# Moving the hand-overs of one shared PSUM bank in a fused attention, expert and state-space kernel

## The edit

The users of the shared bank start at slots 1, 5, 9, 13, ... of each sequence's 48. ScalarE's copies stay one slot behind the product (with the product in its new slot), and come ahead of the exponential of that slot instead of behind it; VectorE's low parts of the projections come two slots behind instead of one. The token-major latents become item 2 and the first query group item 1. The reciprocals are spread over three slots, the normalization comes one slot later, and the output product runs group by group, each waiting for its own group's normalization.

```diff
+        TOK = 2
+        GROUP_OF = {1: 0, 3: 1, 4: 2, 5: 3}
...
-            return b * LO_ITEMS + (item if item < 2 else item - 1)
+            return b * LO_ITEMS + (item + 1 if item < TOK else item)
...
                     pe.wait_ge(s["neg_cp"], (b - 1) * G + 2)
+                pe.wait_ge(s["q_lo"], lo_done(b, 0))
+            elif item == TOK:
+                if b:
+                    pe.wait_ge(s["neg_cp"], (b - 1) * G + 3)
                 else:
-                    pe.wait_ge(s["q_lo"], 1)
-            elif item == 2:
-                pe.wait_ge(s["q_hi"], b * A_ITEMS + 2)
-            elif item == 3 and b:
-                pe.wait_ge(s["neg_cp"], (b - 1) * G + 3)
-            elif item == 4 and b:
-                pe.wait_ge(s["neg_cp"], b * G)
-            elif item == 5:
-                pe.wait_ge(s["neg_cp"], b * G + 1)
-            if item > 1:
-                pe.wait_ge(s["q_lo"], lo_done(b, item))
+                    pe.wait_ge(s["q_lo"], lo_done(0, 1))
+            elif item == 3:
+                pe.wait_ge(s["q_hi"], b * A_ITEMS + 3)
+            elif item == 4:
+                pe.wait_ge(s["q_lo"], lo_done(b, 3))
+                if b:
+                    pe.wait_ge(s["neg_cp"], b * G)
+            else:
+                pe.wait_ge(s["q_lo"], lo_done(b, 4))
             if item == 0:
...
                            wkv_l[:, 0:3, :].rearrange("p r c -> p (r c)"), xh[0][:, :], xl[0][:, :])
-            elif item == 1:
+            elif item == TOK:
                 for t in range(QT):
...
             else:
-                c = slice((item - 2) * P, (item - 1) * P)
+                g = GROUP_OF[item]
+                c = slice(g * P, (g + 1) * P)
                 last = mm3(pe, ln_bank[:, :], wq_h[:, c], wq_l[:, c], xh[0][:, :], xl[0][:, :])
...
                 act.activation(r_h[64:96, :], ln_bank[64:96, :], ACT.Copy).then_inc(s["q_hi"], 1)
-            elif item == 1:
+            elif item == TOK:
                 if b > 1:
...
             else:
-                g = item - 2
+                g = GROUP_OF[item]
                 if b or g:
...
-        def proj_sync(sp, b, g):
-            sp.wait_ge(s["q_lo"], lo_done(b, g + 3))
+        def proj_sync(sp, b, item):
+            g = GROUP_OF[item]
+            sp.wait_ge(s["q_lo"], lo_done(b, item))
             if b:
...
             pe.wait_ge(s["mx_step"], 2 * i + 2)
+            if i:
+                pe.wait_ge(s["neg_cp"], i)
             if g == 0:
                 pe.wait_ge(s["q_lo"], lo_done(b, 5))
-            elif b == SEQS - 1:
-                pe.wait_ge(s["q_lo"], lo_done(b, 6))
-            elif g == 1:
+            elif b + 1 < SEQS and g == 1:
+                pe.wait_ge(s["q_lo"], lo_done(b + 1, 0))
+            elif b + 1 < SEQS and g == 3:
+                pe.wait_ge(s["q_lo"], lo_done(b + 1, 3))
+            elif b + 1 < SEQS:
                 pe.wait_ge(s["q_lo"], lo_done(b + 1, 1))
-            else:
-                pe.wait_ge(s["q_lo"], lo_done(b + 1, g + 1))
             if g >= 2 and b:
                 pe.wait_ge(s["x_done"], b)
-            if i:
-                pe.wait_ge(s["neg_cp"], i)
             for t in range(QT):
...
-        def inverse_vector(dve, b, half):
+        def inverse_vector(dve, b, tiles):
             dve.wait_ge(s["rs_mm"], (b + 1) * G)
-            for c in (2 * half, 2 * half + 1):
+            for c in tiles:
                 dve.reciprocal(xn[:, c, :], bank[6][:, c * P:(c + 1) * P]).then_inc(s["r_step"], 1)
...
-        def out_tensor(pe, b, tiles):
-            if 0 in tiles:
-                pe.wait_ge(s["y_norm"], (b + 1) * G)
+        def out_tensor(pe, b, groups):
+            if 0 in groups:
                 pe.wait_ge(s["neg_cp"], min((b + 1) * G + 2, GROUPS))
                 if b + 2 < SEQS:
-                    pe.wait_ge(s["q_lo"], lo_done(b + 2, 3))
-            for t in tiles:
-                for g in range(G):
+                    pe.wait_ge(s["q_lo"], lo_done(b + 2, 1))
+            for g in groups:
+                pe.wait_ge(s["y_norm"], b * G + g + 1)
+                for t in range(QT):
                     last = pe.matmul(ln_bank[:, t * P:(t + 1) * P], y_n[:, g, t * P:(t + 1) * P], wvo[:, g, :],
-                                     start=(g == 0), stop=(g == G - 1))
-            if QT - 1 in tiles:
+                                     start=(g == 0 and t == 0), stop=(g == G - 1), skip_group_check=True)
+            if G - 1 in groups:
                 last.then_inc(s["o_mm"], 1)
...
         PAIR_AT = (24, 30)
-        SUM_AT, PV_AT, Y_AT = 34, 36, 39
-        PROJ_AT = {4: (0, 4), 16: (0, 5), 22: (1, 0), 27: (1, 1), 29: (1, 2), 40: (1, 3)}
-        LN_AT = {"stats": 6, "rstd": 9, "norm": 13, "turn": 19, "hi": 20, "lo": 21}
-        INV_AT, INV_HI, INV_LO, SPREAD_AT, NORM_AT, OUT_AT = 72, 74, 75, 76, 77, 81
+        SUM_AT, PV_AT, Y_AT = 34, (36, 38, 39), 40
+        PROJ_AT = {5: (0, 4), 9: (0, 5), 21: (1, 0), 29: (1, 1), 41: (1, 2), 45: (1, 3)}
+        LN_AT = {"stats": 4, "rstd": 7, "norm": 12, "turn": 17, "hi": 18, "lo": 19}
+        INV_AT = {72: (0,), 73: (1,), 74: (2, 3)}
+        INV_HI, INV_LO, SPREAD_AT, NORM_AT, OUT_AT = 75, 76, 77, 78, 81
         TAIL = OUT_AT + 4 - UPS
...
                     sums_tensor(pe, i, 2)
-                for d, tiles in enumerate(([(0, 0)], [(1, 640)], [(2, 1024), (3, 512)])):
-                    if (i := of_group(n, PV_AT + d)) is not None:
+                for at, tiles in zip(PV_AT, ([(0, 0)], [(1, 640)], [(2, 1024), (3, 512)])):
+                    if (i := of_group(n, at)) is not None:
                         values_tensor(pe, i, tiles)
...
                 if (b := ln_at(n, "turn")) is not None:
-                    pe.wait_ge(s["q_lo"], b * LO_ITEMS)
+                    pe.wait_ge(s["neg_cp"], (b - 1) * G + 1)
                     ln_turn_tensor(pe, b)
...
                         spread_tensor(pe, b, g)
-                for d, tiles in enumerate(((0, 1), (2,), (3,))):
+                for d, groups in enumerate(((0, 1), (2,), (3,))):
                     if (b := of_seq(n, OUT_AT + d)) is not None:
-                        out_tensor(pe, b, tiles)
+                        out_tensor(pe, b, groups)
...
         def attn_vector(dve):
-            for item in (0, 2, 3):
+            for item in (0, 1, 3):
                 proj_vector(dve, 0, item)
...
                     max_split_vector(dve, i)
-                if (step := proj_at(n, 1)) is not None and step[1] != 1:
+                if (step := proj_at(n, 2)) is not None and step[1] != TOK:
                     proj_vector(dve, *step)
...
                     ln_lo_vector(dve, b, 0)
-                for half in range(2):
-                    if (b := of_seq(n, INV_AT + half)) is not None:
-                        inverse_vector(dve, b, half)
+                for at, tiles in INV_AT.items():
+                    if (b := of_seq(n, at)) is not None:
+                        inverse_vector(dve, b, tiles)
                 if (b := of_seq(n, INV_LO)) is not None:
...
             for n in range(SLOTS + TAIL):
-                if 0 <= n - LAG < SLOTS:
-                    exp_scalar(act, n - LAG)
                 if (i := of_group(n, NEG_ACT)) is not None:
...
                     inverse_scalar(act, b)
+                if 0 <= n - LAG < SLOTS:
+                    exp_scalar(act, n - LAG)
...
         def attn_sync(sp):
-            for g in range(2):
-                proj_sync(sp, 0, g)
+            for item in (1, 3):
+                proj_sync(sp, 0, item)
             for n in range(SLOTS + TAIL):
...
                     neg_sync(sp, i)
-                if (step := proj_at(n, 2)) is not None and step[1] >= 2:
-                    proj_sync(sp, step[0], step[1] - 2)
+                for item, g in GROUP_OF.items():
+                    if (step := proj_at(n, 9 if g == G - 1 else 3)) is not None and step[1] == item:
+                        proj_sync(sp, *step)
```

## The program it belongs to

```python
def _L0_attn_a_ref(x_bld, Wq, Wkv_down, Wk_up, Wv_up, Wout):   # 16 heads of 64, latent of 32
    q_blhd = jnp.einsum('bld,dhk->blhk', x_bld, Wq)
    latent_bll = jnp.einsum('bld,dc->blc', x_bld, Wkv_down)
    k_blhd = jnp.einsum('blc,chk->blhk', latent_bll, Wk_up)
    v_blhd = jnp.einsum('blc,chk->blhk', latent_bll, Wv_up)
    attn = jnp.einsum('bqhd,bkhd->bhqk', q_blhd, k_blhd) / jnp.sqrt(jnp.asarray(HD, dtype=x_bld.dtype))
    ...
    attn = jax.nn.softmax(jnp.where(mask, attn, neg_inf), axis=-1)
    y_blhd = jnp.einsum('bhqk,bkhd->bqhd', attn, v_blhd)
    return jnp.einsum('bqhd,hdo->bqo', y_blhd, Wout)
...
x = x + _L0_attn_a_ref(_layernorm(x, axis=-1), ...)
```

## The kernel as it stood

| | before |
|---|---|
| median of 3 runs | 3119.74 us |
| profiled execution: its time, its span | 3117.78 us, 3115.9 us |
| mean granted TensorE clock | 0.859 |
| TensorE (PE) busy | 2603.4 us, 84% |
| VectorE (DVE) busy | 1937.4 us, 62% |
| ScalarE (ACT) busy | 1471.5 us, 47% |
| GpSimd (POOL) busy | 1290.9 us, 41% |

### Profiler output for the unedited kernel

The page is one execution under the profiler, slowest core; times in us unless marked ns, Lnnn a source line. Parts: engine busy times, 40 slices in busy tenths (PEclk is TensorE's granted clock), DMA queues, the critical chain, the costliest instruction groups (busy, mean ns, idle before and its releaser), DMA issues.

```text
span 3115.9 us, 62403 instructions
## 1 busy us (share of the span) xinstructions
PE 2603.4 (84%) x21968; PEld 1890.0 (61%) x21968; DVE 1937.4 (62%) x5809; ACT 1471.5 (47%) x2778; POOL 1290.9 (41%) x1816
## 2 busy tenths in 40 slices
PE   3888888888888888888799549999999997897991
PEld 2555555555555555477688436666676665776881
DVE  3565655565656555478566656666666655885666
ACT  1344444444444344356355435555655554663551
POOL 0343433343433333457566622423323321774662
PEclk9898988898989888877599779998998997777996
DMA  6232322222323222011133310000000000112335
GB/s 147 42 45 39 49 36 42 42 44 40 48 39 49 36 39 42 11 52 47 53 86 90 105 48 2 2 2 2 2 2 2 2 2 2 44 47 65 90 89 177
DMA packets 118422, 140.68 MB, mean 45 GB/s; under 512 B 21453, under 2 KB 79954, under 8 KB 118001
## 3 DMA queue, kind: packets, MB, share of 16 engines
q1 hardware_dynamic: 101232, 102.68, 17.6%
q0 software_dynamic: 16896, 34.12, 3.2%
HBM read 45.85 MB, written 40.54 MB: 28 GB/s over the span
## 4 chain that ended last, share of the span: by engine, by line
PE 64%; DVE 19%; ACT 7%; issue 5%; DMA 1%; SPq 1%; POOL 1%; DVEq 1%; ACTq 0%; POOLq 0%
PE psum L448 7%; PE psum L515 6%; PE psum L573 4%; DVE state L1763 3%; PE psum L554 3%; PE psum L1186 3%; PE psum L1560 3%; PE psum L623 3%; DVE psum L457 2%; PE psum L1160 2%; PE psum L1161 2%; PE psum L1162 2%; PE psum L1608 2%; PE psum L306 2%; DVE x_sb L1333 2%
## 5 line engine op out<-in xcount | busy, mean ns | idle before, releaser
L525 ACT ACTIVATE probs_t<-psum 128x512 f32<-128x512 f32 (+1 forms) x768 | 403.6, 528 | 716.0 <-PE psum L515 711.2
L457 DVE CUSTOM_DVE_ANT_0 psum<-psum,causal 128x512 f32<-128x512 f32 (+3 forms) x1024 | 479.2, 513 | 217.8 <-PE psum L448 215.6
L534 POOL TENSOR_SCALAR_AFFINE_SELECT probs_t<-probs_t 128x256 f32<-128x256 f32 x512 | 189.7, 407 | 760.9 <-ACT probs_t L525 760.9
L448 PE MATMUL psum<-ls,qs 96*128 96x512 f32 (+3 forms) x1024 | 367.3, 404 | 148.8 <-DVE mx_raw L457 141.2
L448 PEld LDWEIGHTS psum<-ls,qs 96*128 96x128 f32 x1024 | 210.2, 221 | 384.0 <-DVE mx_raw L457 259.6
L515 PE MATMUL psum<-qs,ls 98*128 98x512 f32 (+3 forms) x1024 | 354.3, 390 | 8.5 <-DMA qs<-neg_row 3.9
L1295 POOL DMA_INDIRECT y_tok<-yb,xb x272 | 267.3, 983 | 177.8 <-issue 128.0
L963 POOL DMA_INDIRECT x_slot<-pay,pos_i x256 | 252.4, 986 | 98.7 <-issue 75.7
L515 PEld LDWEIGHTS psum<-qs,ls 98*128 98x128 f32 x1024 | 226.6, 222 | 51.1 <-DMA qs<-neg_row 16.9
L573 PE MATMUL psum<-probs_t,lat_tok 128*32 128x512 f32 (+3 forms) x2048 | 185.6, 459 | 0.0
L2001 POOL TENSOR_SCALAR dt_r<-dt_v 128x128 f32<-128x128 f32 x16 | 9.2, 578 | 415.5 <-DVE dt_v L1684 415.5
(11 more groups left out here) (334 smaller groups left out, 6917.1 us busy)
## 6 DMA issues: line engine op xcount, KB each, us to landing
qs<-q_h SPq DMA_DIRECT2D x128, 256.0 KB, 6.1
xb<-x_slot SPq DMA_DIRECT2D x272, 66.0 KB
qs<-q_l SPq DMA_DIRECT2D x64, 256.0 KB, 5.7
y<-y_tok SPq DMA_DIRECT2D x32, 512.0 KB, 3.6
y_tok<-yb,xb POOLq DMA_INDIRECT x272
x_sb<-in_x SPq DMA_DIRECT2D x16, 256.0 KB, 5.5
x_slot<-pay,pos_i POOLq DMA_INDIRECT x256, 2.3
out<-x_sb SPq DMA_DIRECT2D x16, 256.0 KB, 2.9
```

What stands on the lines that cost most here:

```text
L448: last = pe.matmul(o[:, at:at + w_q], qs[0:3 * LD, h, qt * P:(qt + 1) * P], ls[b % 2][0:3 * LD, 0:w_q], start=(at == 0), stop=True, skip_g ...
L457: last = dve.tensor_tensor_reduce(out=bank[n % 3][:, at:at + w_q], in0=bank[n % 3][:, at:at + w_q], in1=causal[:, L - w_q:L], scale=1.0, s ...
L525: act.activation(probs_t[:, i % 2, h % HG, UNIT_AT[k]:UNIT_AT[k] + UNIT_COLS[k]], bank[3 + m % 2][:, 0:UNIT_COLS[k]], ACT.Exp).then_inc(s[ ...
L534: last = pool.affine_select(out=p[:, :, at:at + P], in_=p[:, :, at:at + P], compare_op=ALU.is_ge, fill=0.0, base=0, pattern=[[0, 2], [1, P ...
```

## Expected

TensorE was taken to set attention's pace, yet idle 10.6 us a sequence; 7 us less idleness minus up to 1 us for tighter meetings, times 16, gave 96 us: 3120 - 96 = 3024, predicted as 3025 us, 2980 to 3085.

## On the chip

Faster: a run takes 6.1% less time than it did.

The changed kernel takes 2925.83 us (median of 8 runs, 2921.7 to 2939.7) against 3115.86 us in 8 runs of the kernel before: a ratio of 0.9394, 95% interval 0.9375 to 0.9414, about 190 us less. The profiled execution took 2936.9 us with a span of 2935.1 us and a mean granted clock of 0.880.

What follows compares the result with a forecast made beforehand.

Steps and rivals of the forecast that it cites:

- The clock averages 0.86, so denser work may also shift it; I count nothing.: TensorE's clock, averaging 0.86: denser work might shift it, but 0 us was put down for that.
- Three of four query waits go, half of the other 4.1 us goes.: TensorE's idle 10.6 us per attention sequence: 4.9 us of query waits go, and half of the remaining 4.1 us.
- the single gap of 1.63 us: TensorE idle before its next scores while VectorE's low part waits for ScalarE's copy; four make 6.5 us a sequence.
- ScalarE blocks for about 3.4 us, TensorE for perhaps 1.6 us.: New wait: group 3's copy, due some 4 us after group 2's low part, waits for group 2's three DMAs.
- The landing: End of query group 2's three DMAs, put at about 7.4 us after its low part.
- The sum.: Attention: 7 us less idleness a sequence, minus up to 1 us for tighter meetings: 6 us, times 16 = 96 us.
- the idle term: TensorE idle time removed in attention: 6 us a sequence, 96 us in all.
- The other side.: Group 3 costs TensorE the full 3.4 us, other waits return, low parts hold the bank: about 3135 us; slower: 0.08.

## Looking back

### Why the prediction was wrong

The direction was right and the size was half of what was measured: about 95 us were forecast (3025 us, 2980 to 3085), 190 us were measured.

**The main cause.** Each of the query projections made a relay: TensorE's product, ScalarE's copy behind an exponential that itself waited for TensorE, VectorE's low part behind the copy, the maxima behind that, and TensorE's next scores behind them. The new order on ScalarE (copies first), with VectorE's low parts a slot later, takes it away. The kernel before with nothing but these two orders took 2984.5 us (ratio 0.9601); the changed kernel without them took 3046.9 us (0.9829), and with only ScalarE's order put back it took 3030.6 us (0.9761), against 0.9394 for the whole change. The rest of the gain, some 59 us, comes with what else was changed (the slots, the order of the items, the output product), which was not taken apart: TensorE's wait for the maxima is 67.7 us with the orders alone and 15.4 us in the whole change. As a new stop, 62.9 us in all, stands in its place, this does not lower the idle time; it comes out as busy time at a higher clock (0.90 to 0.94). And the greater part of the gain reaches the time through the clock: in the 15 steady sequences of attention TensorE's idle time fell by 58.5 us and its busy time, for the same matmuls, by 107.0 us, at a granted clock of 0.94 instead of 0.86.

**"The clock averages 0.86, so denser work may also shift it; I count nothing."** This is the step that failed. It left out 107 of 165.5 us. The kernel before with matmuls *added* in the gaps, and VectorE waiting as long as before, ran at 0.91 and was about 40 us faster. The rows to price it were in the trace of before: a stretch of 4 us with 0.79 us of matmuls is followed by some 6 us at 0.50, in which a pair of score products takes 0.80 us that takes 0.50 us in the changed kernel at a full clock. In 15 sequences the clock stood at half for 324 us before the change and for 123 us after it.

**"Three of four query waits go, half of the other 4.1 us goes."** The mechanism was right: in 15 sequences TensorE's wait for the maxima fell from 120.4 to 15.4 us, the one for normalized values from 19.1 to 6.5 us. What was missed is that a low part was followed on VectorE by the layer norm's statistics, so that two waits of TensorE, 1.62 and 1.84 us, stood 0.8 us apart; behind this pair TensorE ran at 0.50 for some 6 us, while the single gap of 1.63 us that the prediction reasoned from was followed by no fall.

**"ScalarE blocks for about 3.4 us, TensorE for perhaps 1.6 us."** The new wait is there, at query group 3, whose copy must wait until group 2's DMAs have emptied the one buffer, but is 6.45 us on ScalarE and 4.29 us on TensorE. The landing was sized well: the copy starts 8.2 us after group 2's low part has ended (655.27 - 647.11), against 7.4 forecast. The time at which the copy is due was not. It was reckoned with slots of 1.58 us, the average of the sequence; the four slots between the products of groups 2 and 3 hold little but the scores and take 648.49 - 645.36 = 3.1 us instead of 6.3. With a buffer of its own for group 2 this wait is gone and the kernel takes 2807.7 us, 118 us less than with the change alone: the change gave so much back through it, though not all as waiting. In attention 69.0 us of it are idle time and 40.2 us busy time, at a clock of 0.98 instead of 0.94.

**The sum.** 6 us of idle time a sequence, 96 us in all, were forecast; 58.5 us over 15 sequences came, 3.9 us each. (The stretch up to the first sequence's end is 22.9 us shorter too, 9.2 us of it idle time.) The waits for the maxima gave more than was put down for the query waits, 7.0 us a sequence against 4.9, but the new stop took 4.2 us instead of 1.6. So the idle term was too large and the clock, put at nothing, more than made up for it: the two errors had opposite signs, and only the second one was large.

**The other side.** That the group 3 wait brings the others back and costs more than is won did not happen. The waits for the maxima stayed away, and ScalarE's stop comes once a sequence only. Why they stay away was not tested by itself.

### What to carry to other kernels

In an in-order pipeline, put what another engine waits for (a copy out of a shared bank) ahead of what can itself wait (an exponential of the same slot), and price idle time of TensorE with the half clock behind it: look at the granted clock in windows of a few microseconds, not at its mean, and behind every stop of a kind, not behind one (7.0 us on average here, 14 at most). When a hand-over is moved closer to another, reckon the time between them from the slots at that place, with the transfers that empty the buffer, not from the average slot; a buffer that another part of the kernel leaves unused at that time can take one of the transfers without extra space. And if a kernel's clock is well under 1.00 in a stretch where TensorE is busy most of the time, as here (0.86, with 86% busy), matmuls whose result is not needed, put into its gaps, tell cheaply whether gaps are the reason.

### What the runs showed of the hardware

Adding work made the kernel faster: 80 units of transposed scores issued seven times instead of once, in the gaps of TensorE, took it from 3111 to 3072 us, with the attention clock at 0.91 instead of 0.86. The Trainium skill, "TensorE: Matmul & The Clock Gate", section "HAM oscillation — how this bites in real kernels", tells of a kernel whose waits for DMAs send TensorE back to the slow clock in every iteration. The changed kernel agrees: 14 stops of 4.25 to 4.51 us, behind a buffer that three DMAs had to empty, did so: behind each the clock was at 0.50, for 7.0 us on average and between about 3 and 14 us.

The same total of idle time can go with different clocks. The kernel with only the two orders has 102.0 us of idle TensorE in its 15 sequences and a clock of 0.90; the changed kernel has 99.8 us and 0.94. In windows of 1 us the clock stood at half for 208 us in the first and 123 us in the second. The idle time of the first lies in more and shorter stops, that of the second mostly in one stop a sequence. That how the idle time is divided makes the difference was only argued, not isolated.

Gaps of the same length can be followed by different clocks. In the kernel before, a gap of 1.63 us was followed by no fall, and two gaps of 1.62 and 1.84 us, 0.8 us apart, by some 6 us at 0.50; in the changed kernel nearly equal stops were followed by about 3 to 14 us at half clock.

The stages behind attention, whose code is the same in all the kernels, take 1784.6 us in the kernel before and 1793.0 us after. In the other six kernels they take 1781.1 to 1797.3 us, with TensorE busy for 1490 to 1509 us at 0.84 or 0.85. The 8 us between before and after thus lie within what one profiled execution differs from another, and are not to be put down to the change.
